# First edge products and their bias one unit further ahead; the leaky operation first in VectorE's step

### What is the reference?

```python
for l in range(5):
    h = _leaky(x @ W1[l] + b1[l]) @ W2[l] + b2[l]
    e = _leaky(edge_attr @ We1[l] + be1[l]) @ We2[l] + be2[l]     # edge_attr: 53125 x 32, slope 0.1
    msg = h[src] * e * dot_scale[l]
    agg = jax.ops.segment_sum(msg, dst, num_segments=n)
    out = x + agg * res_w[l]
    mu = jnp.mean(out, axis=-1, keepdims=True)
    var = jnp.mean(jnp.square(out - mu), axis=-1, keepdims=True)
    x = (out - mu) * jax.lax.rsqrt(var + LN_EPS) * ln_g[l] + ln_b[l]
```

### Which lines change?

TensorE makes the first products of units s+4 and s+5 at even s, ahead of its scatter; before it made those of s+3 and s+4 at odd s, so a pair is made one step earlier. ScalarE adds the bias of unit s+3 instead of s+2. The turning of attributes in layer 0, its copy and its cast go one pair further ahead to match. In VectorE's step the leaky operation of unit s+2 comes ahead of the sum of unit s+1, and `add_sums` goes from ahead of both to behind the product.

```diff
--- before.py
+++ after.py
@@ -795,9 +795,9 @@
                     pool.wait_ge(rows_kept, m + 1)
                     nc.gpsimd.tensor_tensor(X[:, b, :], X[:, b, :], X1[:, b, :], ALU.add).then_inc(rows_added, 1)
 
-                for s in range(-6, ALL_STEPS + 10):
-                    if s % 2 == 0 and s // 2 + 3 < PAIRED:
-                        cast_sources(s // 2 + 3)
+                for s in range(-8, ALL_STEPS + 10):
+                    if s % 2 == 0 and s // 2 + 4 < PAIRED:
+                        cast_sources(s // 2 + 4)
                     if 0 <= s < ALL_STEPS:
                         rest(s)
                         low_part(s)
@@ -1002,11 +1002,11 @@
                 high_rows(3)
                 mid_rows(2)
                 mid_rows(3)
-                for s in range(-4, ALL_STEPS + 10):
-                    if s % 2 == 0 and s // 2 + 2 < PAIRED:
-                        keep_attr(s // 2 + 2)
-                    if 0 <= s + 2 < ALL_STEPS:
-                        bias_edges(s + 2)
+                for s in range(-6, ALL_STEPS + 10):
+                    if s % 2 == 0 and s // 2 + 3 < PAIRED:
+                        keep_attr(s // 2 + 3)
+                    if 0 <= s + 3 < ALL_STEPS:
+                        bias_edges(s + 3)
                     if 0 <= s - 1 < ALL_STEPS:
                         mid_part(s - 1)
                     if 0 <= s < ALL_STEPS:
@@ -1406,10 +1406,10 @@
 
                 def turn_attr(q):
                     pe.wait_ge(src_cast, q + 1)
-                    if q >= 2:
-                        pe.wait_ge(src_hot, 4 * (q - 1))
-                    elif q == 1:
-                        pe.wait_ge(attr_ready, 1)
+                    if q >= 3:
+                        pe.wait_ge(src_hot, 4 * (q - 2))
+                    else:
+                        wait(pe, attr_ready, q)
                     for j in range(QUAD):
                         last = nc.tensor.transpose(spread_ps[:, j * P:(j + 1) * P], packed[:, q % 2, j, :], ident[:, :])
                     last.then_inc(attr_turned, 1)
@@ -1417,7 +1417,7 @@
                 def spread_sources(g):
                     q, i = g // 4, g % 4
                     if i == 0:
-                        pe.wait_ge(attr_ready, min(q + 2, PAIRED))
+                        pe.wait_ge(attr_ready, min(q + 3, PAIRED))
                     wait(pe, src_hot, g)
                     for k in range(QUAD):
                         last = nc.tensor.matmul(spread_ps[:, k * P:(k + 1) * P],
@@ -1456,12 +1456,12 @@
 
                 pe.wait_ge(edge_weights_ready, 1)
                 pe.wait_ge(h_summed, 4)
-                for s in range(-4, ALL_STEPS + 2):
+                for s in range(-6, ALL_STEPS + 2):
                     early, late_one = s % 2 == 0, s % 2 == 1
                     g = 4 * (s // 2 + 1)
                     spreads = 0 <= g < 4 * PAIRED
-                    if early and s // 2 + 2 < PAIRED:
-                        turn_attr(s // 2 + 2)
+                    if early and s // 2 + 3 < PAIRED:
+                        turn_attr(s // 2 + 3)
                     if spreads and late_one:
                         spread_sources(g + 2)
                     if 0 <= s + 1 < ALL_STEPS:
@@ -1472,9 +1472,9 @@
                         gather(s)
                     if spreads and early:
                         spread_sources(g + 1)
-                    if late_one and 0 <= s + 3 < ALL_STEPS:
-                        hidden_edges(s + 3)
+                    if early and 0 <= s + 4 < ALL_STEPS:
                         hidden_edges(s + 4)
+                        hidden_edges(s + 5)
                     if 0 <= s - 2 < ALL_STEPS:
                         scatter_rows(s - 2)
                     for m, t in groups_at(s):
@@ -2131,18 +2131,18 @@
                             take_sums(taken_at[s])
                         if spreads and s % 2 == 1:
                             hot_sources_of(g)
+                        if 0 <= s + 2 < ALL_STEPS:
+                            leaky_edges(s + 2)
                         if 0 <= s + 1 < ALL_STEPS:
                             e_sum(s + 1)
-                        if s in taken_at:
-                            add_sums(taken_at[s])
-                        if 0 <= s + 2 < ALL_STEPS:
-                            leaky_edges(s + 2)
                         if spreads:
                             hot_sources_of(g + s % 2)
                         if 0 <= s + 1 < STEPS:
                             hot_targets(s + 1)
                         if 0 <= s < ALL_STEPS:
                             product(s)
+                        if s in taken_at:
+                            add_sums(taken_at[s])
                         if spreads and s % 2 == 0:
                             hot_sources_of(g + 1)
                         for m, t in groups_at(s):
```

### Where does the old version spend its time?

How to read it: one execution, slowest core, us unless ns; L and a number is a source line. 1 busy time by engine, 2 the same in 40 slices (tenths; PEclk the granted TensorE clock), 3 DMA queues, 4 the chain that set the end, 5 groups by cost and what they waited for, 6 DMA issues and landing times.

```text
span 2537.4 us, 63029 instructions
## 1 busy us (share of the span) xinstructions
PE 2046.9 (81%) x23505; PEld 1664.7 (66%) x23506; DVE 1890.7 (75%) x3203; ACT 1111.5 (44%) x1954; POOL 1490.4 (59%) x1444
## 2 busy tenths in 40 slices
PE   2466649875987567777777899999999999999997
PEld 0233329875987545656665778777877788777875
DVE  8766669668233569888888887878888888888786
ACT  3666650111011133333333456555665556565654
POOL 1777776003777015555555567666776667666776
PEclk7555559887988779888899999999999999999998
DMA  6111111000211212223222333333333334333332
GB/s 231 20 25 20 25 25 27 1 1 4 28 26 22 42 47 85 85 88 95 85 90 81 126 114 127 124 115 114 126 126 114 113 116 136 110 117 114 127 126 65
DMA packets 229867, 207.07 MB, mean 82 GB/s; under 512 B 135939, under 2 KB 144387, under 8 KB 228587
## 3 DMA queue, kind: packets, MB, share of 16 engines
q1 hardware_dynamic: 216299, 196.33, 25.9%
q0 software_dynamic: 13312, 7.27, 1.3%
HBM read 151.39 MB, written 52.13 MB: 80 GB/s over the span
## 4 chain that ended last, share of the span: by engine, by line
PE 53%; DVE 23%; ACT 10%; issue 9%; POOL 2%; ACTq 2%; DVEq 1%; DMA 0%; SPq 0%; POOLq 0%
PE e_ps L1363 14%; PE agg_ps L1159 12%; PE agg_ps L1383 8%; ACT adj L1056 7%; PE z_ps L1355 7%; PE agg_ps L1403 7%; DVE adj L2014 4%; DVE adj L2008 3%; DVE adj L2035 3%; DVE adj L2025 2%; POOL adj L763 2%; PE agg_ps L1423 1%; DVE adj L2058 1%; DVE outs L1821 1%; PE e_ps L1446 1%
## 5 line engine op out<-in xcount | busy, mean ns | idle before, releaser
L768 POOL TENSOR_TENSOR adj<-adj 128x512 bf16<-128x512 f32 x410 | 459.3, 1120 | 307.5 <-ACT adj L947 307.5
L763 POOL TENSOR_TENSOR adj<-adj 128x512 f32<-128x512 f32 x410 | 454.9, 1110 | 282.0 <-ACT adj L942 276.5
L734 POOL DMA_INDIRECT slots<-staged,slot_at x416 | 451.1, 1084 | 189.7 <-issue 130.7
L942 ACT ACTIVATE adj<-adj 128x512 bf16<-128x512 f32 x410 | 258.3, 630 | 548.5 <-DVE adj L2008 544.1
L1363 PE MATMUL e_ps<-adj 128*128 128x128 f32 x3280 | 476.8, 290 | 26.9 <-DVE adj L2014 19.2
L1363 PEld LDWEIGHTS e_ps<-adj 128*128 128x128 f32 x3280 | 416.5, 199 | 74.1 <-DVE adj L2014 64.1
L2000 DVE TENSOR_TENSOR adj<-e_ps,adj 128x512 f32<-128x512 f32 x410 | 282.7, 689 | 228.1 <-PE e_ps L1363 226.5
L1159 PE MATMUL agg_ps<-parts,adj 128*128 128x194 bf16 (+1 forms) x3750 | 337.1, 252 | 66.9 <-ACT parts L1087 66.9
L1383 PE MATMUL agg_ps<-adj 128*128 128x64 bf16 x9840 | 386.1, 195 | 1.4 <-DVE adj L2008 1.3
L1383 PEld LDWEIGHTS agg_ps<-adj 128*128 128x128 fp8e4 x9840 | 372.3, 99 | 5.8 <-issue 1.6
L1159 PEld LDWEIGHTS agg_ps<-parts,adj 128*128 128x128 bf16 (+1 forms) x3750 | 329.7, 100 | 70.1 <-ACT parts L1087 67.9
(11 more groups left out here) (267 smaller groups left out, 2026.8 us busy)
## 6 DMA issues: line engine op xcount, KB each, us to landing
adj<-turned_attr SPq DMA_DIRECT2D x164, 256.0 KB, 3.0
adj<-hot_sources SPq DMA_DIRECT2D x164, 256.0 KB, 3.6
adj<-hot_targets_in SPq DMA_DIRECT2D x164, 256.0 KB, 2.7
slots<-cat SPq DMA_DIRECT2D x8, 1394.0 KB, 17.8
adj<-slots SPq DMA_DIRECT2D x41, 272.0 KB, 3.2
turned_attr<-adj SPq DMA_DIRECT2D x41, 256.0 KB, 3.4
hot_sources<-adj SPq DMA_DIRECT2D x41, 256.0 KB, 2.0
hot_targets_in<-adj SPq DMA_DIRECT2D x41, 256.0 KB, 2.0
```

What stands on the lines that cost most here:

```text
L734: nc.gpsimd.indirect_dma_start(out=slots, out_offset=bass.IndirectOffsetOnAxis(ap=slot_at[:, t:t + 1], axis=0), in_=staged[:, k % 2, j, :] ...
L763: nc.gpsimd.tensor_tensor(rest_u[:, u % 2, :, :], msg_u[:, u % 2, :, :], parts_u[:, u % 3, :, 0, :], ALU.subtract).then_inc(rest_done, 1)
L768: nc.gpsimd.tensor_tensor(parts_u[:, u % 3, :, 2, :], rest_u[:, u % 2, :, :], parts_u[:, u % 3, :, 1, :], ALU.subtract).then_inc(low_done, 1)
```

### What were the times without the change?

| | before |
|---|---|
| median of 3 runs | 2540.79 us (2540.34 to 2542.47) |
| the profiled execution's time | 2539.45 us |
| its span | 2537.4 us |
| TensorE (PE) busy | 2046.9 us, 81% |
| VectorE (DVE) busy | 1890.7 us, 75% |
| GpSimd (POOL) busy | 1490.4 us, 59% |
| ScalarE (ACT) busy | 1111.5 us, 44% |
| TensorE from 1000 to 2500 us | 1364.1 us busy, granted clock 0.97 |

### What was predicted before the run?

TensorE was taken to bound layers 1 to 4, VectorE to be near its bound in layer 0. Gains of 15 us in layers 1 to 4 and 18 us in layer 0 sum to 33 us: 2508 us, range 2484 to 2535 us.

### What happened to the run time?

Run time went down by 1.7%.

The changed kernel takes 2500.12 us (median of 4 runs, 2495.44 to 2501.77) against 2541.63 us for the kernel before (4 runs). The ratio is 0.9832, with an interval from 0.9815 to 0.9849: it is 41.5 us faster, well clear of the noise. The profiled execution was the fastest of the four (2495.44 us, span 2493.5 us), so the spans of the two profiles differ by 43.9 us (2537.4 and 2493.5).

What follows compares the result with a forecast made beforehand.

Steps and rivals of the forecast that it cites:

- the leaky operation fills VectorE's wait for the edge products: Layer 0: leaky operation fills VectorE's wait of 0.54 us a step, 44 us for 82 steps; 18 us counted.
- 26 us of the wait back: Layer 0: part of the 44 us returns as longer wait for the spread sources (8.1 us today); 18 us counted.
- layers 1 to 4 gain 15 us: Layers 1 to 4: most of TensorE's 16.0 us idle on the leaky operation goes, leaving only the sum to wait for.
- The factor of 1020/900: Layers 1 to 4: scales the 16.0 us of idle time seen over 900 us to all four layers, giving 15 us.
- TensorE is the bound of layers 1 to 4: Layers 1 to 4: TensorE's groups follow almost without a gap, idle only 22.2 us in 900 before its edge products.
- contention of a leaky operation with GpSimd: All five edge layers: leaky operation meeting GpSimd's takes 1.10 us, otherwise 0.68; mostly hidden under products, not in layer 0.
- the way to the slow side: Edge layers: contention or bias holds the leaky operation, delaying each sum 0.05 us in 410 steps: 2561 us; slower 0.09.

### Why was the prediction right in its total and wrong in how it was made up?

The change has three parts, and kernels with some of them were measured: the look-ahead (TensorE's first edge products and their bias one unit further ahead), the leaky operation first (ahead of the sum in VectorE's step), and the late completion (`add_sums`, the completion of the take, behind the product instead of between sum and leaky operation). What was measured, by the parts of the change that a kernel had (layers 1 to 3 as the mean of the three; 82 steps a layer):

| look-ahead | leaky first | late completion | layer 0 | layers 1 to 3 | median us |
|---|---|---|---|---|---|
| no | no | no | 505.9 | 275.3 | 2541.6 |
| no | no | yes | 506.8 | 271.7 | 2529.4 |
| yes | no | no | 516.5 | 276.2 | 2553.2 |
| yes | no | yes | 509.1 | 271.8 | 2530.8 |
| no | yes | yes | 488.0 | 299.5 | 2621.3 |
| yes | yes | no | 478.0 | 278.4 | 2528.2 |
| yes | yes | yes | 471.3 | 272.3 | 2500.1 |

The leaky operation first with the old look-ahead and the completion in its old place was not run.

**The main cause of the 41.5 us.** Layer 0 gives 34.6 of the 43.9 us by which the spans of the profiles differ. It comes from the leaky operation ahead of the sum, with the look-ahead that makes its input ready: with the leaky operation alone put back, layer 0 took 509.1 us instead of 471.3. Three fifths of that (23.1 of 37.7 us) are not a wait that is filled but busy time: VectorE's own instructions are together 19.4 us shorter, as fewer begin inside one of GpSimd's, and overlap more in the record (inside one of GpSimd's begin 17 of 84 leaky operations instead of 48, and 55 of 82 target masks instead of 76). The four other layers give 10.8 us, and these come from the late completion of the take: alone it brought layers 2 and 3 from 275.0 to 270.9 us, while the leaky operation's place made no gain there (271.8 us with it behind the sum, 272.2 with it first).

**Said: 33 us faster, 2508 us. Measured: 41.5 us, 2500.1 us.** The range of 2484 to 2535 us held it, and that is in part luck: layer 0 gave 16.6 us more than was counted, the other layers 4.2 us less and by a part of the change that had no term, and these errors have opposite signs.

**Said: in layer 0 the leaky operation fills VectorE's wait for the edge products; 44 us go, 18 us are kept.** The wait went, and 34.6 us were kept, but most of the way was another. VectorE in layer 0, in us:

| kernel | wait before the source masks | before the leaky operation | before the sum | before the take | busy | layer 0 |
|---|---|---|---|---|---|---|
| before | 15.4 | 13.7 | 47.3 | 1.9 | 432.5 | 505.9 |
| leaky first and late completion, old look-ahead | 14.3 | 64.7 | 8.7 | 5.0 | 400.1 | 488.0 |
| look-ahead and late completion, leaky behind the sum | 27.8 | 4.5 | 13.7 | 21.1 | 446.5 | 509.1 |
| whole change | 30.4 | 4.5 | 0.6 | 16.9 | 423.4 | 471.3 |

The wait before the sum fell by 46.7 us, close to the 44. But with the look-ahead and the late completion, and the leaky operation still behind the sum, it had already fallen to 13.7 us, and layer 0 was no shorter, since the time came back before the masks, before the take and as busy time. Putting the leaky operation first then took 37.7 us off: 13.1 us of this wait, 4.2 us before the take and 23.1 us of busy time, while the wait before the masks grew by 2.6 us. The term of the sum that the prediction had, the filled wait, is thus the smaller one; the larger, the time that VectorE's instructions lose when they meet GpSimd's, it had only as a cost.

From the kernel before to the whole change, I expected 26 us of the wait back, and 30.0 came: 15.0 us before the source masks, as said, and 15.0 us before the take, which I had not named. Two gains were not counted at all. The bias, one unit ahead, no longer keeps the leaky operation waiting: 13.7 to 4.5 us, 9.2 us. And VectorE was busy for 9.1 us less (432.5 to 423.4 us). Of these, 5.0 us are shorter instructions (3.5 us of it the completion of the take); the rest is overlap in the records, where an instruction that waits for nothing begins up to 0.08 us before the one ahead of it ends. The idle times add up: 46.7 + 9.2 - 15.0 - 15.0 = 25.9 us, against 25.4 us by VectorE's windows of the layer; with the 9.1 us of busy time the latter are the 34.5 us.

**Said: layers 1 to 4 gain 15 us, since TensorE's wait for sum and leaky in line goes away when the leaky operation goes first. This step failed.** They gained 10.8 us, and by another part of the change. The wait did go (6.4 to 2.2 us in layer 2), but putting the leaky operation first is worth nothing there. (The factor of 1020/900 was low too: the four layers are 1094 us long.) The operation now begins right behind the product, while GpSimd is in its second operation, and both are held up: leaky operation 771 to 1018 ns, GpSimd's operations 1110 to 1297 and 1120 to 1205 ns. A unit's chain on GpSimd is then 1.30 + 0.74 (its wait for ScalarE's copy) + 1.21 = 3.24 us, 266 us in 82 units, of the layer's 272.2; its slack before the first operation fell from 23.9 to 1.4 us. That this chain sets the pace was shown by halving its second operation in these layers (which leaves half of the messages' third parts stale): 272.2 to 260.4 us a layer. The halving also takes contention away from VectorE, so the 12 us measure GpSimd's work together with the meetings that it causes.

**Said nothing of the late completion.** I listed it in the change and gave it no term, though it stood between the sum and the leaky operation for which the edge products wait. Alone it made the kernel 12 us faster (2529.4 us): 4.1 us a layer in layers 2 and 3, and nothing in layer 0 (505.9 to 506.8 us), where VectorE then waited for the edge products all the same (47.3 to 55.2 us before the sum). Put back alone in the whole change it costs 28 us, and there by another way, since it then stands ahead of the product: 6.0 us a layer in layers 1 to 3 (in layer 2 GpSimd is busy for 214.5 instead of 210.1 us and idle for 63.7 instead of 62.1), and 6.7 us in layer 0, about half of which may be chance: a kernel with the same instructions in layer 0 took 3.4 us more there than the changed one.

**Said: TensorE is the bound of layers 1 to 4, as it follows group on group almost without a gap.** After the change it is not. With GpSimd's operation halved, the same matmuls of layer 2 were done in 260.3 us instead of 269.4 at the same granted clock of 1.00, and in the kernel before they had taken 268.6 us: at least 8 to 9 us of what the profile counts as busy were waits. So its busy share could not show that it was the bound before.

**Said: contention of a leaky operation with GpSimd (1.10 against 0.68 us) is mostly hidden under the products, except in layer 0.** It was the other way round. In layers 1 to 4 it used up what the shorter wait could have given, because GpSimd is held up as well, and I looked only at VectorE's side. In layer 0 the new place meets GpSimd less than the old one (with the look-ahead in both, 17 of 84 leaky operations begin inside one of GpSimd's instead of 48, and they take 749 ns each instead of 939). Against the kernel before nothing was won or lost there: 755 ns.

**Said as the way to the slow side: the leaky operation is held by its bias and delays the sum.** It did not happen with the look-ahead: VectorE idles under 0.1 us in layer 2 before the leaky operation. The new order with the old look-ahead shows how near it was: product, copy, bias, leaky operation and sum became a ring of 3.58 us, VectorE idled 75 us a layer before the leaky operation, and the kernel took 2621.3 us. The price that I had put on it, 0.05 us a step, was far too small for that case (80 us over 410 steps are 0.19 us).

**What stays open.** Why the look-ahead makes VectorE meet GpSimd more in layer 0, and which of GpSimd's operations hold the target masks up there, was not followed one by one. Whether GpSimd or TensorE set the pace of layers 1 to 4 before the change was not tested either. TensorE's granted clock in layer 0 also rose, from 0.88 to 0.94, and with it an edge product's mean time fell from 319 to 282 ns. That is not the main cause of the gain: with the leaky operation put back these stand at 0.91 and 288 ns, and layer 0 takes 509.1 us.

### What carries over to other kernels?

Before moving an operation to fill a wait, list every engine that it will meet in its new place, and price the meeting on both sides; here GpSimd had 24 us of slack in a layer, and the new order used it up. Ask whether the input of an operation comes earlier too before giving it an earlier place: here the new order and the late completion with the old look-ahead cost 79 us, the look-ahead alone cost 11 us, and the three parts together gained 41. Look for small operations between two links of a chain, in each order that a change makes: the later place of the take's completion, about half a microsecond in 50 of 82 steps, was worth 12 us alone and 28 us with the two others. And a wait that ends in the rows is no gain by itself: the look-ahead alone took 30 us of wait from before the sum in layer 0, and the layer took 10.6 us longer.

### What did the runs show of the hardware that was not expected?

Of a leaky operation on VectorE and an operation on GpSimd that overlap, the one that begins later takes nearly as long as if it had first waited for the other's end; the one that began first is not held up by it. Three records of the changed kernel show it (start, duration in us):

```profile
1799.50 1.09 POOL L768 TENSOR_TENSOR adj<-adj 128x512 bf16<-128x512 f32 x1 [0.74 <-ACT adj L947]
...
1799.74 1.40 DVE L2014 SCALAR_TENSOR_TENSOR adj<-adj 128x512 f32<-128x512 f32 x1
...
1800.55 1.54 POOL L763 TENSOR_TENSOR adj<-adj 128x512 f32<-128x512 f32 x1
```

Alone the leaky operation takes 0.68 us and one of GpSimd's 1.09 us. The leaky operation at 1799.74 us would end at 1801.27 us if it had first waited for GpSimd's end at 1800.59 us and then taken its 0.68 us; it ended at 1801.14 us. GpSimd's next, if it had waited for that end, would end at 1802.23 us; it ended at 1802.09 us. GpSimd's first, inside which the leaky operation began, took its 1.09 us all the same. So it is on average, by the timelines of layers 1 to 4:

| us, mean of one | before | after |
|---|---|---|
| leaky operation that began inside none of GpSimd's | 0.68 | 0.68 |
| leaky operation that began inside one of GpSimd's | 0.97 (118 of 326) | 1.31 (169 of 326) |
| GpSimd's operation that began inside no leaky operation or completion | 1.10 | 1.11 |
| GpSimd's operation that began inside one of these | 1.23 (80 of 655) | 1.42 (278 of 653) |

In the kernel with the new order, the late completion and the old look-ahead, 312 of 326 leaky operations began inside one of GpSimd's; they took 1.03 us, and GpSimd's kept their 1.10 us.

The Trainium skill says of this in "SBUF — State Buffer" (section "SBUF: two separate sides") that the port pair which VectorE and GpSimd share is "an **exclusive lock**, not a bandwidth split", taken also by a VectorE operation with two SBUF inputs against a GpSimd operation that reads SBUF, and held for the whole of the instruction that starts first. The traces agree, up to the 0.13 and 0.14 us by which the two ended sooner than that.

TensorE's granted clock as the profile gives it did not always show in the matmuls: from 100 to 400 us it stood at 0.53 (near the lower of its two levels, 1.2 GHz) in the profile before and at 1.00 (the upper, 2.4 GHz) in the one after, with 187.1 us busy in both, and the matmuls of L1137 there had a median of 409 ns in the one and 410 ns in the other. The clock of a whole run (0.874 and 0.954) therefore says nothing of this change; the clock of a stretch has to be held against the duration of one matmul in it.
